# A six-layer decoder on one core: another split of the long convolution's matmuls, junk matmuls in the first group, weights loaded later, and all five orders rewritten

## The chip, the core and the metric

One NeuronCore of a Trainium2 chip runs the whole kernel in one launch. The metric is the device time in microseconds, as a median of repeated runs. Five engines work side by side, each through a fixed list of instructions of its own: TensorE (PE, matmuls, and PEld, its weight loads), VectorE (DVE), ScalarE (ACT), GpSimd (POOL) and SyncE (SP), which here issues every DMA. They wait for each other on semaphores.

## The reference, cut to what matters

Sixteen sequences of 128 positions with 256 channels pass six residual blocks, each followed by a layer norm without weights:

```python
x = _layernorm(x + _L0_attn_ref(x, qkv, o_proj, gamma, beta))        # single-head causal attention
x = _layernorm(x + _L0_xattn_ref(x, k, bias, ctx, ctx, 8))           # long convolution, below
x = _layernorm(x + _L0_ffn_ref(x, w1, g1, w2, g2, w3, g3))           # ternary FFN, quantised activations
x = _layernorm(x + _L1_attn_ref(x, Wr, Wk, Wv, Wo, decay, ...))      # recurrence with decay
x = _layernorm(x + _L1_xattn_ref(x, ctx, mask, Wq, bq, Wk, ...))     # 16-head cross attention, 4 key heads
x = _layernorm(x + _L1_ffn_ref(x, w_gating, w_linear))               # gated FFN in fp8
```

The part whose matmuls are changed is the long convolution. For each of 16 heads, all pairs of 8 by 8 channels are multiplied, convolved along the 256 channel positions with the head's taps `k`, multiplied by the context again and summed over one channel index:

```python
kv = vr[:, :, :, None, :] * x2r[:, :, None, :, :]
y = irfft(rfft(kv, n=2 * L) * rfft(k, n=2 * L))[..., :L]
y = y + kv * skip
out = einsum('bhijl,bhil->bhjl', y, x1r)
```

## The kernel before

**Tiling.** The 16 sequences go in 8 groups of two (`GB` = 2), so a tile has 128 partitions, two sequences and 256 channels. A group passes through "programs" named by a letter: `a` (attention and long convolution in `front`, and the last block in `ffn`), `c` (ternary FFN, and the recurrence in `recurrent`; for group 0 the recurrence is `r`), `q` (queries of the cross attention), `x` and `y` (its scores for the two sequences), `o` (its output product). `k` makes keys and values of the context for all groups ahead of their use and spills those of six groups to HBM; `s` is the set-up of the weights. Eight PSUM banks are dealt out to the stations: A0 and A1 to `a`, C0 and C1 to `c`, E0, E1, EQ, EY to the rest.

**Order.** Each program is a generator that yields between steps. `together` (line 296) walks a string of letters, one string for each engine in the table `ORDER`, and each letter lets its program emit one step. The strings are written out. So an engine takes its steps in just this order, and a step whose semaphore is late holds back all that stands behind it on its engine.

**Set-up.** Three ternary weights (w1T, w2T, w3T) and three fp8 weights (gate, up, lin) arrive in halves in staging tiles. For a ternary weight ACT sums absolute values (L569), PE adds them over partitions (L1078), DVE makes the mean (L756 to L758), ACT takes a tanh in place (L574) and DVE rounds (L762). w1T and w3T share two staging tiles, so w3T is loaded after the rounding of w1T. All loads are issued by SP in one queue. Keys need `w_xkv` (1 MB) and `bk` (256 KB), which are the semaphore `loaded_f`; they are the program `w` of SP, loaded ahead of w1T.

**Group 0 at the start.** `front` on PE: transposes of Z (L1089), the score factors (L1114), the values (L1095), scores (L1122); ACT takes the exponential (L607), PE transposes it (L1128), ACT copies it (L611), PE multiplies by V (L1133), DVE adds the residual and normalises into X (L818 to L793), PE transposes X (L1089), ACT copies this to XTA (L614), POOL makes the product SK with the context (L485), PE the skip matmul (L1141). Around these stand steps of `k` (L1292), which need only the context and `w_xkv`.

**The convolution.** Its eight units (L1142 to L1159) are pairs of `hq` (four heads) and `pair` (which two of the four). The convolution over 256 positions is a Toeplitz product in 128-blocks: the same taps make both halves of the output from both halves of the input (L1157, 256 columns), and the lower taps add input half 0 to output half 1 (L1158, 128 columns). DVE multiplies by the context (L841) and reduces (L845). An f32 matmul shows as two records.

**The end.** `ffn(g)` transposes X (L1089), multiplies into the two gate products (L1185), transposes the product (L1192) and multiplies down (L1199). For the last group `a_free` (line 227) makes it wait until `ffn` of group 6 has given its output (`nf_out`). After the last output product (L1371) `keep_clock(EQ, 56)` issues 56 small bf16 matmuls whose result nobody reads (L1101).

Of the kernel before, what the change touches and what calls it, by code (L numbers as in the profile page):

```python
# [6 lines left out]
P = 128  # L7
# [21 lines left out]
def build_decoder(nc, a):  # L29
# [4 lines left out]
    with ctx:  # L34
# [48 lines left out]
        xin, cnat, ccolA, ccolE = sb("xin", [GB, DIM]), sb("cnat", [GB, DIM]), sb("ccolA", [4, HALVES, GB, P // 4]), sb("ccolE", [HALVES, GB, P])  # L83
# [232 lines left out]
        def _(sp):  # L316
# [12 lines left out]
            def ctx_load(g):  # L329
# [3 lines left out]
                for k in range(HALVES):  # L333
                    for b in range(GB):
                        src = group(a["ctxT"], g)[b:b + 1, k * P:(k + 1) * P, :]
                        sp.dma_start(ccolA[:, :, k, b], src.rearrange("b p (q s) -> (b p) q s", q=4)).then_inc(sems["ctx_a"], 16)

            def by_k(w):
                return w.rearrange("(k p) n -> p k n", p=P)
# [9 lines left out]
            def set_up():  # L349
# [22 lines left out]
                for i, w in ((3, "gate"), (4, "up"), (5, "lin")):  # L372
                    yield
                    stage_load(i, w)

            def keys_weights():
                yield
                load("f", w_xkv[:], a["w_xkv"].rearrange("(k p) v n -> p k v n", p=P))
                load("f", bk[:], a["L1_xattn_bk"].partition_broadcast(P))

            def attention_weights():
# [5 lines left out]
                load("e", w_xo[:], by_k(a["L1_xattn_Wo"]))  # L387

# [51 lines left out]
            together(ORDER["sp"], s=set_up(), w=keys_weights(), t=attention_weights(), a=each_group(front), k=keys(), v=reloads(), o=each_group(store))  # L440
# [302 lines left out]
        def _(dve):  # L743
# [52 lines left out]
            def front(g):  # L796
# [37 lines left out]
                for u in range(8):  # L834
                    yield
                    hq, pair = u // 2, u % 2
# [3 lines left out]
                    cc = ccolA[:, hq].rearrange("p k b (h e i) -> p (k b h) e i", e=2, i=8)[:, :, pair]  # L840
                    sig(nc.vector.tensor_tensor(z, y, cc.unsqueeze(2).broadcast_to([P, HALVES * GB * 2, 8, 8]), ALU.mult), "b_z")  # L841
# [205 lines left out]
        def _(pe):  # L1047
# [55 lines left out]
            def front(g):  # L1103
# [19 lines left out]
                sig(ins, "a_sc")  # L1123
                yield
# [9 lines left out]
                sig(ins, "a_y")  # L1134
                yield
# [29 lines left out]
                sig(ins, "b_oT")  # L1165

# [222 lines left out]
        "ssasaakasakkakaasakksakkkkakkkkaakkakakakkskkkkkkkkkckcckckackkaakkakcakcckckkkakkararrarararakaarak"  # L1389
# [76 lines left out]
```

## Time and profile before

| | |
|---|---|
| median of 3 runs | 843.23 us (842.44 to 844.05) |
| the profiled execution | 842.44 us, of which the span from first to last instruction 840.4 us |
| PE busy | 95% of the span |
| DVE, ACT, POOL busy | 77%, 63%, 40% |
| DMA | 41.2 MB, most of it in the first 55 us |

The profile is one execution. A busy share is an average: PE is nearly full from about 180 us to 810 us, and has gaps at the start, between 120 and 180 us, and in the last 30 us. A record of PE covers its own pipeline, so successive records overlap; the distance between starts is what a matmul costs in a dense stretch.

### The profile page before, as it was taken

The numbers are of one execution on the slowest core, as the hardware profiler recorded it, in microseconds if no ns is written. First come the engines' busy times: TensorE is split into PE (matmuls) and PEld (weight loads), VectorE is DVE, ScalarE is ACT, GpSimd is POOL, SyncE is SP. The second block draws the span as 40 slices with busy tenths as digits, with TensorE's granted clock in tenths as the row PEclk, the third lists the DMA queues.
The fourth block names the chain that finished last, engine by engine and source line by source line (L and its number), as shares of the span: only waits on it lengthen the run. The fifth ranks groups of instructions, "written<-read, shape, count | busy, mean of one in ns | idle before, by whom it ended". The sixth has DMA issues, their size and how long they took to land.

```text
span 840.4 us, 13906 instructions
## 1 busy us (share of the span) xinstructions
PE 798.8 (95%) x4610; PEld 613.1 (73%) x4610; DVE 650.6 (77%) x1696; ACT 528.8 (63%) x1315; POOL 335.6 (40%) x419
## 2 busy tenths in 40 slices
PE   6898997899999999999999999999999999999984
PEld 5564666688878777876888768877788778877762
DVE  1778778797989787998878987898888877746553
ACT  3766723763565697448754697359834787669653
POOL 0786875264255214632434233722443142121200
PEclk9999999999999999999999999999999999999997
DMA  8986311001002000200101011000110000000000
GB/s 319 342 259 241 88 64 26 0 14 25 2 34 56 1 1 4 73 0 2 38 14 26 1 64 64 1 1 5 35 51 1 1 23 30 1 13 2 13 1 25
DMA packets 40517, 41.20 MB, mean 49 GB/s; under 512 B 19072, under 2 KB 34944, under 8 KB 40064
## 3 DMA queue, kind: packets, MB, share of 16 engines
q1 hardware_dynamic: 40448, 40.33, 14.9%
q8 instruction: 37, 0.61, 0.3%
q14 instruction: 32, 0.26, 0.1%
HBM read 31.93 MB, written 8.39 MB: 48 GB/s over the span
## 4 chain that ended last, share of the span: by engine, by line
PE 77%; DVE 9%; ACT 8%; issue 3%; POOL 2%; DMA 2%; SPq 0%; POOLq 0%; DVEq 0%; ACTq 0%
PE bank L1371 12%; PE bank L1332 10%; PE bank L1157 6%; PE bank L1350 6%; PE bank L1095 6%; PE bank L1360 5%; PE bank L1292 5%; PE bank L1185 3%; PE bank L1158 3%; PE bank L1225 3%; PE bank L1355 3%; PE bank L1089 2%; PE bank L1338 2%; PE bank L1238 2%; PE bank L1199 1%
## 5 line engine op out<-in xcount | busy, mean ns | idle before, releaser
L1332 PE MATMUL bank<-XTE,w_xq 128*128 128x256 f32 x512 | 122.0, 381 | 2.6 <-ACT QA L716 2.1
L724 ACT ACTIVATE S<-S,mx 128x128 f32<-128x128 f32 x256 | 99.4, 394 | 28.3 <-DVE mx L1026 28.0
L1371 PE MATMUL bank<-w_xo,OX 128*128 128x256 f32 x512 | 115.9, 379 | 0.0
L1332 PEld LDWEIGHTS bank<-XTE,w_xq 128*128 128x128 f32 x512 | 94.4, 190 | 20.4 <-issue 4.4
L1371 PEld LDWEIGHTS bank<-w_xo,OX 128*128 128x128 f32 x512 | 95.2, 190 | 12.2 <-issue 0.2
L1023 DVE SCALAR_TENSOR_TENSOR S<-bank,rq,xmask 128x128 f32<-128x128 f32 x256 | 71.5, 342 | 23.9 <-PE bank L1350 19.9
L715 ACT ACTIVATE QS<-bank,per_partition_sb 128x256 f32<-128x256 f32 x128 | 60.9, 475 | 28.4 <-PE bank L1332 28.2
L1157 PE MATMUL bank<-prod,taps_sb 128*128 128x256 f32 x256 | 77.6, 385 | 0.3 <-DVE Zc L841 0.3
L1350 PEld LDWEIGHTS bank<-KTX,QA 128*128 128x128 f32 x512 | 62.7, 191 | 11.5 <-issue 7.5
L1350 PE MATMUL bank<-KTX,QA 128*128 128x128 f32 x512 | 67.8, 279 | 2.2 <-ACT QA L716 1.7
L310 POOL TENSOR_TENSOR prod<-XTA,ccolA 128x256 f32<-128x256 f32 x96 | 59.1, 648 | 25.4 <-DVE prod L310 14.4
L1360 PE MATMUL bank<-PT,VX 128*128 128x512 f32 x128 | 64.9, 602 | 0.1
L716 ACT ACTIVATE QA<-bank,per_partition_sb 128x256 f32<-128x256 f32 x128 | 61.3, 479 | 0.0
L510 POOL TENSOR_TENSOR H<-H,g 128x1024 f32<-128x1024 f32 x16 | 38.0, 2374 | 57.1 <-ACT Q L660 57.1
L731 ACT ACTIVATE PT<-bank 128x512 f32<-128x512 f32 x64 | 37.7, 604 | 35.5 <-PE bank L1355 35.3
L456 POOL TENSOR_TENSOR rq<-vq,minus_half 128x8 f32<-128x8 f32 x32 | 54.2, 1694 | 2.7
L1158 PEld LDWEIGHTS bank<-prod,taps_sb 128*128 128x128 f32 x256 | 48.6, 190 | 6.6
L736 ACT ACTIVATE OX<-bank,bv_sb 128x512 f32<-128x512 f32 x64 | 42.9, 692 | 16.2 <-PE bank L1360 15.9
L1158 PE MATMUL bank<-prod,taps_sb 128*128 128x128 f32 x256 | 49.2, 274 | 0.0
L724 ACT ACTIVATION_READ_ACCUMULATOR S<-S,mx 128x1 f32 x256 | 49.1, 192 | 0.0
L841 DVE TENSOR_TENSOR Zc<-bank,ccolA 128x512 f32<-128x512 f32 x64 | 43.5, 680 | 6.7 <-PE bank L1158 6.5
L1030 DVE TENSOR_TENSOR S<-S,rs 128x512 f32<-128x512 f32 x64 | 45.6, 712 | 2.2
(231 smaller groups left out, 1749.2 us busy)
## 6 DMA issues: line engine op xcount, KB each, us to landing
keys_spilled<-KTX SPq DMA_DIRECT2D x6, 512.0 KB, 3.4
values_spilled<-VX SPq DMA_DIRECT2D x6, 512.0 KB, 4.4
KTX<-keys_spilled SPq DMA_DIRECT2D x6, 512.0 KB, 3.7
VX<-values_spilled SPq DMA_DIRECT2D x6, 512.0 KB, 4.6
xin<-in_x SPq DMA_DIRECT2D x8, 256.0 KB, 3.0
taps_sb<-in_taps SPq DMA_DIRECT2D x1, 2048.0 KB, 13.5
cnat<-in_ctx SPq DMA_DIRECT2D x8, 256.0 KB, 2.8
ccolA<-in_ctxT SPq DMA_DIRECT2D x32, 64.0 KB, 2.8
```

Source lines behind the costliest of these rows:

```text
L310: ins = eng.tensor_tensor(prod[:, hq % 2, k, b].rearrange("p (h j i) -> p h j i", i=CONV_CH, j=CONV_CH), v.unsqueeze(2).broadcast_to([P, 4 ...
L456: return gp.tensor_tensor(out, var, minus_half[:, 0:int(np.prod(var.shape[1:]))], ALU.pow)
L715: nc.scalar.activation(QS[:, h], q, ACT.Square, bias=bq[:, hh:hh + 1])
L716: ins = nc.scalar.activation(QA[:, n % 2, h], q, ACT.Identity, bias=bq[:, hh:hh + 1])
L724: ins = nc.scalar.activation(S[:, b, seq(h)], S[:, b, seq(h)], ACT.Exp, bias=mx[:, b, h:h + 1], accum_out=sm[:, b, h:h + 1])
L1023: ins = nc.vector.scalar_tensor_tensor(s3[:, h], EB[b][:, seq(h)], rq[:, n % 2, b * XGROUP + h:b * XGROUP + h + 1], xmask[:], ALU.mult, AL ...
L1157: nc.tensor.matmul(out[:, :, h], taps[:, hq * 4 + head, 0:P], mv_, start=True, stop=False, skip_group_check=True)
L1158: ins = nc.tensor.matmul(out[:, GB:, h], taps[:, hq * 4 + head, P:], mv_[:, :GB], start=False, stop=True, skip_group_check=True)
L1332: ins = nc.tensor.matmul(cols(EQ)[:, h], w_xq[:, k, hh * XDIM:(hh + 1) * XDIM], XTE[:, k], start=k == 0, stop=k == HALVES - 1)
L1350: ins = nc.tensor.matmul(EB[b][:, seq(h)], QA[:, n % 2, h, seq(b)], KTX[g % 2][:, b, n], start=True, stop=True)
L1360: sig(nc.tensor.matmul(EB[b][:], VX[g % 2][:, b, n * XDIM:(n + 1) * XDIM], PT[:, b], start=True, stop=True), f"e_o{b}")
L1371: ins = nc.tensor.matmul(rows(EY)[:, b], OX[:, h, b], w_xo[:, n * XGROUP + h], start=n == 0 and h == 0 and b == 0, stop=n == XKV - 1 and h ...
```

## The change

**Convolution.** A unit is now `hq` and `lb`, the half of the output positions, with all four heads. Half 0 takes four matmuls of 128 columns, half 1 eight. The products and the sums are the same; the tile `ccolA` is laid out with the half outermost, and DVE reads and writes contiguous pieces.

```diff
-                    out = (A0, A1)[u % 2][:].rearrange("p (m h n) -> p m h n", m=HALVES * GB, h=2)
-                    for h in range(2):
-                        head = pair + 2 * h
-                        mv_ = prod[:, hq % 2, :, :, head * 64:(head + 1) * 64].rearrange("p k b n -> p (k b) n")
-                        nc.tensor.matmul(out[:, :, h], taps[:, hq * 4 + head, 0:P], mv_, start=True, stop=False, skip_group_check=True)
-                        ins = nc.tensor.matmul(out[:, GB:, h], taps[:, hq * 4 + head, P:], mv_[:, :GB], start=False, stop=True, skip_group_check=True)
+                    out = (A0, A1)[u % 2][:].rearrange("p (b h n) -> p b h n", b=GB, h=4)
+                    for h in range(4):
+                        mv_ = prod[:, hq % 2, :, :, h * 64:(h + 1) * 64]
+                        if lb == 0:
+                            ins = nc.tensor.matmul(out[:, :, h], taps[:, hq * 4 + h, 0:P], mv_[:, 0], start=True, stop=True)
+                        else:
+                            nc.tensor.matmul(out[:, :, h], taps[:, hq * 4 + h, 0:P], mv_[:, 1], start=True, stop=False)
+                            ins = nc.tensor.matmul(out[:, :, h], taps[:, hq * 4 + h, P:], mv_[:, 0], start=False, stop=True)
...
-                    cc = ccolA[:, hq].rearrange("p k b (h e i) -> p (k b h) e i", e=2, i=8)[:, :, pair]
+                    cc = ccolA[:, lb, hq].rearrange("p b (h i) -> p (b h) i", i=8)
...
-                    turned = OT[:].rearrange("p k b (q h e j) -> p (k b) q h e j", q=4, h=2, e=2)[:, :, hq, :, pair]
-                    ins = nc.vector.tensor_reduce(turned, Zc[:, u % 2].rearrange("p (m h j i) -> p m h j i", m=HALVES * GB, h=2, i=8), AX, ALU.add)
+                    ins = nc.vector.tensor_reduce(OT[:, lb, :, hq * 32:(hq + 1) * 32],
+                                                  Zc[:, u % 2].rearrange("p (b q i) -> p b q i", b=GB, i=8), AX, ALU.add)
```

**Junk matmuls.** In group 0 only, PE issues 24 after the scores, 30 after the product with V, 24 after the skip matmul and 60 after the convolution's last transposes, 138 in all, into the bank EY:

```diff
                 sig(ins, "a_sc")
+                if g == 0:
+                    pe.wait_ge(sems["pool_const"], 2)
+                    keep_clock(EY, 24)
...
                 sig(ins, "a_y")
+                if g == 0:
+                    keep_clock(EY, 30)
...
+                if g == 0:
+                    keep_clock(EY, 24)
...
                 sig(ins, "b_oT")
+                if g == 0:
+                    keep_clock(EY, 60)
```

**Loads.** SP's programs `w` and `t` are gone; their loads are part of the set-up, behind w3T:

```diff
                 stage_load(2, "w3T")
-                for i, w in ((3, "gate"), (4, "up"), (5, "lin")):
-                    yield
-                    stage_load(i, w)
-
-            def keys_weights():
-                yield
+                load("f", bk[:], a["L1_xattn_bk"].partition_broadcast(P))
                 load("f", w_xkv[:], a["w_xkv"].rearrange("(k p) v n -> p k v n", p=P))
...
+                for i, w in ((3, "gate"), (4, "up"), (5, "lin")):
+                    yield
+                    stage_load(i, w)
```

**Orders.** All five strings are new; of PE's, the first and last lines:

```diff
-        "ssasaakasakkakaakasakksakkkkakkkkaakkakakakkskkkkkkkkkckcckckackkaakkakcakcckckkkakkararrarararakaarak"
+        "sassasasaaasakkakkakkkkkakaaskaaakakkkkkkkckccakkcacakkakkakckkckcakckkkkaraaaaaraararkakrkrkkkkkrkk"
...
-        "aaaaaaaaaaa"
+        "aoaaaaaaaaa"
```

What they move is shown at three places. First ACT's list for group 0. `stage` and `w_gv` are the set-up's tiles (tanh and absolute sums), S is the exponential of the scores, PT its transposed copy, KX keys. Before:

```order
L600 ACTIVATE QT<-bank 128x512
L603 ACTIVATE V<-bank 128x512
L607 ACTIVATE S,sm<-S,mx 128x128 x2
L611 ACTIVATE PT<-bank 128x256
L688 ACTIVATE KX<-bank 128x512
L574 ACTIVATE stage<-stage,inv_mean 128x1024 x2
L688 ACTIVATE KX<-bank 128x512
L614 ACTIVATE XTA<-bank 128x512
```

And now:

```order
L595 ACTIVATE QT<-bank 128x512
L598 ACTIVATE V<-bank 128x512
L569 ACTIVATE stage<-stage,inv_mean 128x1024 x2
L564 ACTIVATE w_gv,abs_sum<-stage 128x1024 x2
L602 ACTIVATE S,sm<-S,mx 128x128 x2
L569 ACTIVATE stage<-stage,inv_mean 128x1024 x2
L606 ACTIVATE PT<-bank 128x256
L564 ACTIVATE w_dn,abs_sum<-stage 128x1024 x2
L609 ACTIVATE XTA<-bank 128x512
```

The exponential now stands behind the tanh of w1T and the absolute sums of w2T, the copy PT behind the tanh of w2T, and XTA behind the absolute sums of w3T.

Second, PE's list over the same time, from the scores to the skip matmul. Before:

```order
L1122 MATMUL bank<-XTA,QT 128x128 x4
L1292 MATMUL bank<-w_xkv_sb,ccolE 128x512 x2
L1128 MATMUL bank<-ident,S 128x128 x2
L1078 MATMUL bank<-abs_sum,ones 128x1 x2
L1133 MATMUL bank<-V,PT 128x256 x2
L1292 MATMUL bank<-w_xkv_sb,ccolE 128x512 x4
L1089 MATMUL bank<-ident,X 128x128 x4
L1292 MATMUL bank<-w_xkv_sb,ccolE 128x512 x2
L1141 MATMUL bank<-SK,skip_w 128x512
```

And now:

```order
L1117 MATMUL bank<-XTA,QT 128x128 x4
L1096 MATMUL bank<-ident_bf 128x128 x24
L1073 MATMUL bank<-abs_sum,ones 128x1 x2
L1126 MATMUL bank<-ident,S 128x128 x2
L1131 MATMUL bank<-V,PT 128x256 x2
L1096 MATMUL bank<-ident_bf 128x128 x30
L1084 MATMUL bank<-ident,X 128x128 x4
L1073 MATMUL bank<-abs_sum,ones 128x1 x2
L1141 MATMUL bank<-SK,skip_w 128x512
L1096 MATMUL bank<-ident_bf 128x128 x24
L1298 MATMUL bank<-w_xkv_sb,ccolE 128x512 x4
```

Four steps of `k` (L1292, eight matmuls) stood ahead of the skip matmul; now none does, and junk matmuls stand in the gaps.

Third, PE's list around the last output product. G is the activated gate of group 6's `ffn`, A8T its transposed product, S and PT the scores of group 7. Before:

```order
L1371 MATMUL bank<-w_xo,OX 128x256 x8
L1101 MATMUL bank<-ident_bf 128x128 x56
L1192 MATMUL bank<-ident_bf,G 128x128 x16
L1199 MATMUL bank<-w_ln,A8T 128x256 x16
L1089 MATMUL bank<-ident,X 128x128 x4
```

And now:

```order
L1198 MATMUL bank<-ident_bf,G 128x128 x8
L1366 MATMUL bank<-PT,VX 128x512
L1205 MATMUL bank<-w_ln,A8T 128x256 x16
L1377 MATMUL bank<-w_xo,OX 128x256 x8
L1096 MATMUL bank<-ident_bf 128x128 x56
L1084 MATMUL bank<-ident,X 128x128 x4
```

The end of `ffn` of group 6 moved from behind the last output product to ahead of it. On ACT the gelu of group 6 (with its table load) now stands ahead of the last two copies PT.

## Rows read from the trace of the kernel before

**Rows 1.** The page, part 1: busy time, share of the span, instructions.

```profile
PE 798.8 (95%) x4610; PEld 613.1 (73%) x4610; DVE 650.6 (77%) x1696; ACT 528.8 (63%) x1315; POOL 335.6 (40%) x419
```

**Rows 2.** By stretch: length, busy PE, PEld, DVE, ACT, POOL; clock, DMA share, GB/s.

```profile
0.00:32.00 32.00, 22.31 (x92) 15.36 (x93) 10.49 (x29) 15.19 (x27) 7.50 (x16) 1.00 0.93 320
32.00:120.00 88.00, 85.46 (x362) 51.61 (x361) 67.07 (x225) 55.97 (x93) 71.16 (x65) 1.00 0.59 197
120.00:180.00 60.00, 52.63 (x313) 42.01 (x312) 50.49 (x132) 30.54 (x74) 28.86 (x36) 1.00 0.06 14
```

**Rows 3.** Timeline of SP's queue: start us, us, operation, tile.

```profile
7.89 0.56 SPq L319 DMA_DIRECT2D taps_sb<-in_taps  x1
...
10.50 11.49 SPq L336 DMA_DIRECT2D ccolA<-in_ctxT  x4
22.03 2.33 SPq L346 DMA_DIRECT2D stage<-in_w2T  x2
```

**Rows 4.** DMA issues: count, KB each, median us from issue to landing.

```profile
taps_sb<-in_taps SPq DMA_DIRECT2D x1, 2048.0 KB, 13.5
...
stage<-in_w2T SPq DMA_DIRECT2D x2, 512.0 KB, 4.7
```

**Rows 5.** Timeline of group 0's start on all engines: [idle before <-releaser].

```profile
15.91 1.04 ACT L569 ACTIVATE w_gv<-stage 128x1024 fp8e4<-128x1024 f32 x1
...
19.77 0.40 ACT L607 ACTIVATE S<-S,mx 128x128 f32<-128x128 f32 x1 [1.35 <-DVE mx L811]
...
21.24 0.38 ACT L611 ACTIVATE PT<-bank 128x256 f32<-128x256 f32 x1 [0.59 <-PE bank L1128]
...
22.16 2.19 ACT L574 ACTIVATE stage<-stage,inv_mean 128x1024 f32<-128x1024 f32 x2
...
22.64 3.60 PE L1292 MATMUL bank<-w_xkv_sb,ccolE 128*128 128x512 f32 x8
...
26.49 0.74 DVE L793 TENSOR_SCALAR X<-UA,mv_a,rstd_a 128x256 f32<-128x256 f32 x2 [0.92 <-POOL rstd_a L456]
...
27.30 1.65 POOL L485 TENSOR_TENSOR SK<-X,cnat 128x512 f32<-128x512 f32 x1 [0.85 <-DVE X L793]
...
30.45 1.12 PE L1141 MATMUL bank<-SK,skip_w 128*128 128x512 f32 x2 [0.80 <-POOL skip_w L475]
```

**Rows 6.** Timeline of PE: two units of the convolution, then f32 matmuls of 128 columns.

```profile
192.51 0.60 PE L1157 MATMUL bank<-prod,taps_sb 128*128 128x256 f32 x2
...
193.82 3.62 PE L1095 MATMUL bank<-w_rkv_sb,XTC 128*128 128x256 f32 x16
...
782.25 1.95 PE L1350 MATMUL bank<-KTX,QA 128*128 128x128 f32 x16
784.08 1.99 PE L1332 MATMUL bank<-XTE,w_xq 128*128 128x256 f32 x8
```

**Rows 7.** Timeline of the last 35 us, with the clock of one stretch below.

```profile
807.02 1.28 ACT L635 ACT_TABLE_LOAD   x1
808.31 2.00 ACT L635 ACTIVATE G<-G 128x1024 bf16<-128x1024 bf16 x2
...
809.66 3.29 PE L1101 MATMUL bank<-ident_bf 128*128 128x128 bf16 x56
810.08 0.68 DVE L1036 TENSOR_TENSOR UE<-X,bank 128x512 f32<-128x512 f32 x1
...
813.44 0.73 DVE L793 TENSOR_SCALAR X<-UE,mv_e,rstd_e 128x256 f32<-128x256 f32 x2 [0.93 <-POOL rstd_e L456]
...
814.68 1.95 PE L1199 MATMUL bank<-w_ln,A8T 128*128 128x256 fp8e4 x16 [0.84 <-ACT A8T L640]
...
820.83 1.09 PE L1089 MATMUL bank<-ident,X 128*128 128x128 f32 x4 [4.20 <-issue]
...
822.89 5.12 PE L1185 MATMUL bank<-w_gf,X 128*128 128x512 fp8e4 x16 [0.97 <-ACT X L620]
...
823.00:825.00 2.00, 2.00 (x6) 0.63 (x5) 0.21 (x1) 0.21 (x1) 0.00 (x0) 0.50 0.00 0
```

More of the change, by code:

```diff
@@ L82, in build_decoder @@
         X = [sb(f"X{i}", [GB, DIM]) for i in range(XBUF)]
-        xin, cnat, ccolA, ccolE = sb("xin", [GB, DIM]), sb("cnat", [GB, DIM]), sb("ccolA", [4, HALVES, GB, P // 4]), sb("ccolE", [HALVES, GB, P])
+        xin, cnat, ccolA, ccolE = sb("xin", [GB, DIM]), sb("cnat", [GB, DIM]), sb("ccolA", [HALVES, 4, GB, P // 4]), sb("ccolE", [HALVES, GB, P])
         stats, mv, veps, rstd = ({s: sb(f"{n}_{s}", w) for s in "aceg"} for n, w in (
@@ L308, in products @@
                     v = XTA[:, k, seq(b)][:, heads].rearrange("p (h i) -> p h i", i=CONV_CH)
-                    w = ccolA[:, hq, k, b].rearrange("p (h j) -> p h j", j=CONV_CH)
+                    w = ccolA[:, k, hq, b].rearrange("p (h j) -> p h j", j=CONV_CH)
                     ins = eng.tensor_tensor(prod[:, hq % 2, k, b].rearrange("p (h j i) -> p h j i", i=CONV_CH, j=CONV_CH),
@@ L335, in ctx_load @@
                         src = group(a["ctxT"], g)[b:b + 1, k * P:(k + 1) * P, :]
-                        sp.dma_start(ccolA[:, :, k, b], src.rearrange("b p (q s) -> (b p) q s", q=4)).then_inc(sems["ctx_a"], 16)
+                        sp.dma_start(ccolA[:, k, :, b], src.rearrange("b p (q s) -> (b p) q s", q=4)).then_inc(sems["ctx_a"], 16)
             def by_k(w):
@@ L438, in store @@
                 sp.dma_start(group(a["out"], g).rearrange("b p d -> p b d"), X[g % XBUF][:]).then_inc(sems[f"stored{g % XBUF}"], 16)
-            together(ORDER["sp"], s=set_up(), w=keys_weights(), t=attention_weights(), a=each_group(front), k=keys(), v=reloads(), o=each_group(store))
+            together(ORDER["sp"], s=set_up(), a=each_group(front), k=keys(), v=reloads(), o=each_group(store))
             assert n_loads == for_group
@@ L835, in front @@
                     yield
-                    hq, pair = u // 2, u % 2
+                    hq, lb = u // 2, u % 2
                     dve.wait_ge(sems["b_yps"], nth(g, 8, u))
@@ L1141, in front @@
                 sig(nc.tensor.matmul(A1[:], skip_w[:], SK[:].rearrange("p b d -> p (b d)"), start=True, stop=True), "b_skip")
+                if g == 0:
+                    keep_clock(EY, 24)
                 for u in range(8):
                     yield
-                    hq, pair = u // 2, u % 2
+                    hq, lb = u // 2, u % 2
                     if hq == 0:
@@ L1397 @@
+        "caqaccqaxayxacyoaaqaaxyqxqcxocqyxycyaqaqcaxqyxacqaoqycxaqxayxaccacaaqaaxaaqoxcyaqxcccayaxcacyaqacoya"
+        "xyaxaqacyqcocqqcxyqycxaqyaaxoyaqycacxccyxqoxcaaqcaaqcaaaaaacqxcyacqxyxyaoacayxqaxyqaxqycocqaaxaacqxc"
+        "qyxcyqayaaoaxcaxqyccqacxayqayacacocacaxqxcyacaxacqyxqyaqoaqayxyqcyqcxocqyaxcqycxqyxqoayqxcyqxcaccyox"
+        "cqccycyxayaxcaxcocqyaxqyxyqxoaqayqxyaqyxaxqoqayxqyqxayxoaqayxqyxyqxaoqyxqxyqyxaqoxayqaxyaxyaoxyaxaya"
+        "aoaaaaaaaaa"
     ),
     "dve": (
[L1399 removed]
@@ L1405 @@
-        "xayxoaqayaxoyxaqyxayxqaxyxayaaaaoaoaaaaaaaaaaaa"
+        "aasssasssassaaasssaksaasaasakaaaaaaaaaaaakascacakccccaaccccakaccacaaaaaaaakaaaaraaaarararkararacrckr"
+        "aacacacaacccaaqaccaxayaqcaacaaacayaaacxaccacyqcxcyaxacacqcycayxxaacyacqxycaaxcaccaaccaaaaqxcaoacaaac"
+        "yaaaxacaocayccxacycxyqcaccacqaxaayxcayacaaqayxcxyacccaaccyaxqyaaccaaaaaacaaaaaaaaaaoxaccaocycacayacx"
+        "qcaaaccxaacyaxyqaxcaycyacaqxccacxcacaqaaxaaaayaaaaxaacaaaacyacoaoxqacxccacacyacyacaacccaaqycaxcyxaca"
@@ new lines @@
+        "aqcqccqccqcqycqxccyxyxyxqyqyxacqaxayaxcyaqcyqxcxayccxcqcyqcxxyccxcqcyccxqxyayxayxaqcxayqyaacqxacayqc"
+        "xqycxyacyxaacaqaxycqxcyccyacycycxqcaqaxyaxaayaxyaacqxqxycxcyyqaxcqycaqcaxaycacqxcqxaycxccxyxqqxyccxc"
+        "aayaayaxaqycxaayqccycqxcqycxqcyaxayacacyxacccyxqxyqcaxccqqxyxyxayayxaqcxayqaacxcaaxqycqccxqycyacxaaa"
+        "caxyccqcxqayycxcycxqxyxqyqyxcaqyxyccqayxcqccyxqcyxcyaqxycaqxcccayxaycxccyyxaxqxyaqyxyxqyxaqyayxaxqqa"
+        "xyqayxayxaqyxqyxyaxqxyqxyyxqaxyqaxyaxyaaxyaxyaayxaaaaaaaa"
```

35 lines of the change are left out of this document (10 added, 25 removed).

## The prediction, made before the changed kernel was run

> **What bounds the kernel.** I read the busy shares first [rows 1]: PE is busy for 95% of the span, every other engine for 77% or less, so PE's work and PE's gaps make the time. The busy time by stretch then says where the gaps are [rows 2]. PE lacks 9.7 us in the first 32 us (most of it before the first weights are there, which stays as it is), 2.5 us in the next 88, and 7.4 us between 120 and 180 us, where the steps of `k` have run out and group 0 starts its queries. Behind that it is nearly full until the last output product at 809.7 us. What follows is a chain of single steps with PE half idle [rows 7]. Such a kernel has two ways to lose: work put into PE's list, and steps of `k` (filler that waits for almost nothing) taken out of a gap and done later, since the dense stretch behind grows by what the gap did not take. It gains by filling the gap at 120 to 180 us and by a shorter end.
>
> **The start: the loads.** `w_xkv` (1 MB), `bk` (256 KB) and the first two pieces of `ccolE` (128 KB each) no longer stand ahead of w1T. That is 1.57 MB, at the 320 GB/s of the first 32 us [rows 2] 4.9 us. SP hung in the four issues of `ccolA` for 11.5 us, until just after the taps had landed at 7.89 + 13.5 = 21.4 us [rows 3, 4], so the queue was full and moves up with the bytes. w2T is then issued at 22.03 - 4.9 = 17.1 us instead of 22.03; its second half goes out about 1.2 us later and lands 4.7 us after that [rows 4], at 23.0 us.
>
> **The start: ACT's list.** What counts is not when loads land but what now waits for them. Before, the exponential of group 0 ran at 19.77 us after 1.35 us of idle time [rows 5]. Now a tanh pair (2.19 us) and the two absolute sums of w2T (1.04 us each) stand ahead of it. Even with all data there this costs 4.3 - 1.35 = 2.9 us. With w2T landing at 23.0 us the sums end at 24.1 and the exponential starts at 24.2, 4.4 us late; it ends at 25.1. The tanh of w2T comes next. It needs the mean, for which PE and DVE took 1.1 us ahead of the tanh at 22.16 in the old list, so it runs from 25.3 to 27.5, and PT is copied at 27.55 instead of 21.24: 6.3 us late (not under 4.5 by the instruction times alone). X moves with it, from 26.49 to 32.8 us, SK starts 0.8 us behind X as before and takes 1.65 us [rows 5]. Here 1.4 us come back: before, the skip matmul at 30.45 us waited not for SK, which ended at 28.95, but for POOL's `skip_w` behind it; that is now made earlier. The skip matmul runs at 35.3 us, 4.9 us late. The absolute sums of w3T stand ahead of XTA on ACT; w3T should land near 32 us, just in time, and if it is 2 us late XTA is too.
>
> **The start: PE's list.** Before, PE did four steps of `k` ahead of the skip matmul; two of them take 3.60 us with drain [rows 5], so four are 6.9 us of work. Now none is done by then. Of the junk matmuls 54 lie ahead of the skip matmul and cost nothing, as PE waits for ACT there. The other 84 (24 and 60) stand in a row with steps of `k` that could run: 56 of them took 3.29 us [rows 7], so 84 cost 4.7 us. Behind at the skip matmul, all counted: 4.9 + 6.9 + 4.7 = **16.5 us**. Bounds: 11.5 (4.5 - 1.4 late, and the last 60 junk matmuls in a gap after all, then with small change) to 20 (w2T and w_xkv later by 3 us).
>
> **Clock.** PE will wait more than 4 us twice before the skip matmul. In the old trace a 4.2 us gap ahead of 820.83 us was followed by a granted clock of 0.50 (1.2 GHz), and the 16 matmuls at 822.89 us took 5.12 us where full speed gives 3.6 [rows 7]. The junk matmuls shorten the gaps but do not close them. Half speed doubles the transposes, the product with V and the skip matmul on the chain, some 2.4 us, and perhaps the first steps of `k`. Bounds 0 (the junk holds the clock) and 5; I take **2**.
>
> **The convolution.** Columns are the same, 768 per unit on average, but 96 records of 128 columns per group stand for 32 of 256 and 32 of 128. An old unit takes 193.82 - 192.51 = 1.31 us; 16 records of 128 columns take 784.08 - 782.25 = 1.83 us, or 0.114 each [rows 6], so 12 records 1.37 us. Over 64 units that is 3.8 us more; by columns alone it is 0. I take **2**, between them, since a third of the old unit is made of 128-column records already. DVE has the same instructions over the same elements, at no cost either way; it has gaps around them.
> Here the Trainium skill speaks against the change: TensorE: Matmul & The Clock Gate, in Part 3, lets weight loads overlap running matmuls only when they go to other row groups, and puts a load of 128 columns at about 107 ns (LDWEIGHTS section). By that rule 256 added loads would add 27 us, an estimate from that page. The trace disagrees: 16 loads and 16 matmuls in 1.83 us leave room for one of the two only.
>
> **Between 32 and 300 us.** The steps of `k` that the start did not do are now available where 9.9 us of gaps were [rows 2]; the new list has them in the recurrence of group 0, and puts convolution units of group 2 between its first queries. ACT's staged copies of gate, up and lin stand closer together and can cost some of it back. Of the 9.9 us I take **6** back; bounds 2 and 9.9.
>
> **The end.** Before, the transposes of group 7 at 820.83 us came 11.2 us after the last output product, since `ffn` of group 6 was finished between and `a_free` waits for it. Now only the norm stands there: it took from 810.08 to 814.17 us [rows 7], and DVE is busy with group 6 for some 0.5 us more, so 5.0 us: 6.2 gained. The gap is then short enough for the clock to hold: 1.5 us more at the matmuls of 5.12 us. Against it, PE does the end of group 6 (1.95 us with drain, and 16 transposes at 3.29 / 56 us, 0.9) ahead of the product: 2.6 lost. And ACT makes the table load and gelu of group 6 (1.28 + 2.00 us [rows 7]) before it copies the last PT; 0.8 of the 3.3 us is hidden, 2.5 lost. Together **2.6** gained; bounds 0 and 5.5.
>
> **The sum.** Against the profiled execution, 842.44 us with 2.0 us around its span: 842.4 + 16.5 + 2 + 2 - 6 - 2.6 = 854.3. That execution was the fastest of three and 0.8 us under the median, so the forecast is **855.1 us**.
>
> **Rivals.**
> *The deferred filler is all recovered.* The price of the start is real only while PE is the bound behind it. If the gaps of 9.9 us close wholly, the start is 11.5 us behind, the clock holds, the new 128-column matmuls cost nothing and the end gains 5.5, the sum is 842.4 + 11.5 - 9.9 - 5.5 + 0.8 = 839. It is faster from the point at which gaps and end together give back more than the start lost. For it: the old gap at 120 to 180 us. Against: it needs every term at its best end. 5%.
> *About even.* One term less lucky, 842 to 845: 6%.
> *The junk is hidden.* If the 60 junk matmuls fall into a wait for keys, 3.3 us less; with more recovered, 845 to 850: 17%.
> *ACT becomes the bound of the set-up.* Gate, up and lin reuse two staging tiles, so each load starts after the copies of the one before and takes about 5 us, while ACT's list has only one or two key copies between; PE's steps of `k` then wait for ACT. Two such waits of 3 to 4 us, with the clock at 0.50 for longer, give 860 to 867: 15%.
> *The weight loads show.* A rule like the one above would show as units of the convolution near twice as long: 64 units by up to 0.8 us, 50 us, near 900. The rows speak against it: 1%.
> *My forecast,* 850 to 860: 56%.
>
> **Chances and range.** A measurement of this kernel can tell about 0.2% from no change, so faster means under 841.5 and slower over 844.9. Faster 0.05, same 0.06, slower 0.89. The range that leaves out 2 in 10 is 846 to 863.
>
> **What would show it.** In the new profile: PT's first copy near 27.5 us and the skip matmul near 35 us, not 21.2 and 30.5; no step of `k` on PE before about 36 us; a clock under 1.00 between 20 and 40 us; PE gaps between 120 and 180 us of 1 to 5 us instead of 7.4; units of the convolution of 0.9 and 1.8 us in turn; the last group's transposes about 5 us after the last output product, and a wait of about 2.5 us on the last PT. The forecast is wrong if w2T is there before 20 us and ACT's list flows, if the gaps at 120 to 180 us stay, or if the long middle, which I took as equally dense in both lists, has new waits of its own: its 600 us are long enough that 1% there is 6 us.

## The result: 2.7% slower, and the profile after

| | before | after |
|---|---|---|
| median | 843.37 us (842.44 to 844.05) | 866.55 us (865.15 to 867.22) |
| the profiled execution, its span | 842.44, 840.4 us | 863.91, 861.4 us |
| mean granted clock | 0.993 | 0.989 |

The ratio is 1.0266, 95% interval 1.0249 to 1.0284: 23.2 us more, where the prediction had 11.9. The time lies above its range (846 to 863). The changed kernel ran 24 times in all, from 862.9 to 868.1 us with a median of 865.6, so differences of 1 us from its 866.55 say little. The profiled execution is 2.6 us under the median: its trace accounts for 21.0 us of the 23.2.

The page of the changed kernel, part 1, and its busy time by stretch (columns as in [rows 2]):

```profile
PE 813.6 (94%) x5004; PEld 632.2 (73%) x5004; DVE 650.6 (76%) x1696; ACT 529.4 (61%) x1315; POOL 328.4 (38%) x419
```

```profile
0.00:32.00 32.00, 14.87 (x91) 13.48 (x92) 7.65 (x21) 14.96 (x26) 2.79 (x13) 0.87 0.93 305
32.00:120.00 88.00, 85.77 (x465) 54.65 (x465) 58.85 (x191) 49.60 (x81) 56.86 (x57) 0.97 0.52 179
120.00:180.00 60.00, 56.04 (x318) 42.04 (x316) 49.49 (x146) 25.03 (x51) 39.91 (x44) 1.00 0.15 49
```

PE now lacks 17.1 us in the first 32 us, where it lacked 9.7 [rows 2], and this at a lower clock; between 120 and 180 us it lacks 4.0 instead of 7.4. The rest is not in these rows. To see where the time goes I matched the traces by equal work: each record of PE counts what its form takes in a dense stretch, junk left out, and the lag is the difference of the times at which two kernels have done the same sum. A lag that grows says that PE was slower there. Only its growth counts: two executions can differ by 1 us before they come to any edit (the first step of `k` at 18.58, 18.88 and 19.62 us in the kernel before and in two variants of its last 30 us, below).

```
us of the kernel before:    42    75   115   186   278   382   541   695   745   807
changed kernel behind:    15.8  18.7  20.1  15.9  16.3  18.5  17.6  21.6  22.7  27.3   end 21.0
```

So there are four parts: some 20 us at the start, 4 back by 186 us, 6 to 7 lost in the long middle, and a few back at the very end (behind 745 us the two orders differ in what is done first).

The start, on all engines, in the timeline of the changed kernel:

```profile
8.70 10.42 SPq L336 DMA_DIRECT2D ccolA<-in_ctxT  x4
...
19.17 1.69 SPq L346 DMA_DIRECT2D stage<-in_w2T  x2
...
25.15 1.06 ACT L564 ACTIVATE w_gv<-stage 128x1024 fp8e4<-128x1024 f32 x1 [4.86 <-DMA stage<-in_w2T]
...
27.24 0.39 ACT L602 ACTIVATE S<-S,mx 128x128 f32<-128x128 f32 x1
...
28.45 0.43 SPq L319 DMA_DIRECT2D w_xkv_sb<-in_w_xkv  x1
...
31.17 0.36 ACT L606 ACTIVATE PT<-bank 128x256 f32<-128x256 f32 x1
...
31.59 2.08 PE L1131 MATMUL bank<-V,PT 128*128 128x256 f32 x4 [2.60 <-ACT PT L606]
...
33.45 3.41 PE L1096 MATMUL bank<-ident_bf 128*128 128x128 bf16 x30
...
37.03 0.73 DVE L788 TENSOR_SCALAR X<-UA,mv_a,rstd_a 128x256 f32<-128x256 f32 x2 [1.28 <-POOL rstd_a L451]
...
39.26 1.10 PE L1141 MATMUL bank<-SK,skip_w 128*128 128x512 f32 x2 [0.44 <-POOL SK L480]
...
41.53 3.65 PE L1298 MATMUL bank<-w_xkv_sb,ccolE 128*128 128x512 f32 x8
```

Before, `w_xkv` had been issued far ahead of this:

```profile
4.97 0.47 SPq L319 DMA_DIRECT2D w_xkv_sb<-in_w_xkv  x1
```

These answer to [rows 3] and [rows 5]: ACT stands still for 4.86 us for w2T with the exponential behind it (19.77 before, 27.24 now), PT comes 9.9 us late, the skip matmul 8.8.

Two units of the convolution in dense stretches, for [rows 6]:

```profile
61.58 1.06 PE L1159 MATMUL bank<-prod,taps_sb 128*128 128x128 f32 x8
62.47 0.38 PE L1078 MATMUL bank<-ident,dscale 128*128 128x128 f32 x2
...
64.41 0.39 PE L1161 MATMUL bank<-prod,taps_sb 128*128 128x128 f32 x2
...
66.19 1.06 PE L1159 MATMUL bank<-prod,taps_sb 128*128 128x128 f32 x8
```

A unit of four products takes 0.89 us, one of eight 1.78. And the end, for [rows 7]:

```profile
827.36 1.28 ACT L630 ACT_TABLE_LOAD   x1
...
828.65 2.00 ACT L630 ACTIVATE G<-G 128x1024 bf16<-128x1024 bf16 x2
...
830.56 1.06 ACT L726 ACTIVATE PT<-bank 128x512 f32<-128x512 f32 x2
...
835.26 3.62 PE L1377 MATMUL bank<-w_xo,OX 128*128 128x256 f32 x16
...
838.72 3.29 PE L1096 MATMUL bank<-ident_bf 128*128 128x128 bf16 x56
...
843.44 0.63 PE L1084 MATMUL bank<-ident,X 128*128 128x128 f32 x4 [1.43 <-DVE X L788]
...
845.04 3.61 PE L1191 MATMUL bank<-w_gf,X 128*128 128x512 fp8e4 x16 [0.97 <-ACT X L615]
```

From the last output product's end to the last transposes it is 4.7 us instead of 11.2, and the 16 matmuls behind them run at 2.4 GHz.

### The profile page after: what moved, and what is told of

Same layout as the page of the kernel before. It is cut to its first block, busy times and chain, and to the rows that moved or that the text cites. A ratio compares the mean times of both kernels' runs of the same rounds, so it can differ in the third digit from the quotient of the medians.

```text
span 861.4 us, 14691 instructions
## 1 busy us (share of the span) xinstructions
PE 813.6 (94%) x5004; PEld 632.2 (73%) x5004; DVE 650.6 (76%) x1696; ACT 529.4 (61%) x1315; POOL 328.4 (38%) x419
## 4 chain that ended last, share of the span: by engine, by line
PE 75%; ACT 10%; DVE 8%; SPq 2%; POOL 2%; issue 2%; DMA 1%; POOLq 0%; DVEq 0%; ACTq 0%
PE bank L1338 11%; PE bank L1377 10%; PE bank L1356 6%; PE bank L1090 6%; PE bank L1298 6%; PE bank L1366 5%; PE bank L1161 3%; PE bank L1159 3%; PE bank L1162 3%; PE bank L1361 2%; PE bank L1231 2%; PE bank L1191 2%; PE bank L1344 2%; PE bank L1244 2%; ACT S L719 2%
## 5 line engine op out<-in xcount | busy, mean ns | idle before, releaser
L1356 PEld LDWEIGHTS bank<-KTX,QA 128*128 128x128 f32 x512 | 62.5, 191 | 11.2 <-issue 9.1
L836 DVE TENSOR_TENSOR Zc<-bank,ccolA 128x512 f32<-128x512 f32 x64 | 43.7, 682 | 11.9 <-PE bank L1159 6.9
L1161 PE MATMUL bank<-prod,taps_sb 128*128 128x128 f32 x256 | 49.9, 277 | 0.1
L1162 PE MATMUL bank<-prod,taps_sb 128*128 128x128 f32 x256 | 49.5, 275 | 0.0
L450 POOL TENSOR_SCALAR vq<-SSQ 128x8 f32<-128x8 f32 x32 | 9.1, 285 | 102.8 <-DVE SSQ L1009 101.2
```

What stands on the lines that cost most here:

```text
L1161: nc.tensor.matmul(out[:, :, h], taps[:, hq * 4 + h, 0:P], mv_[:, 1], start=True, stop=False)
L1162: ins = nc.tensor.matmul(out[:, :, h], taps[:, hq * 4 + h, P:], mv_[:, 0], start=False, stop=True)
L1356: ins = nc.tensor.matmul(EB[b][:, seq(h)], QA[:, n % 2, h, seq(b)], KTX[g % 2][:, b, n], start=True, stop=True)
```

## The experiments

Each was timed in five rounds beside the kernel before, whose median was 843.3 to 843.8 us in these sessions. "New" and "old" order mean the strings of the changed kernel and of the kernel before. They were cut where both have the same number of steps of each letter behind them, on each engine: once behind the fourth output product (some 265 us), once behind the 25th (some 700 us).

### The convolution alone

The change's hunks on the convolution and `ccolA`, nothing else.

> The kernel before, with only the new split of the convolution (one unit of 4 products over a block of keys, one of 8, for two units of 4, 256 and 128 columns) and the new layout of ccolA; every order and load as before. Theory one, the prediction's term: the 256 added weight loads show in part, +2 us in all; the records of the changed kernel make it smaller, a pair of units takes 0.89 + 1.78 = 2.67 us against 2 x 1.31 = 2.62 before, so 32 pairs give +1.6 us, 845.0 us. Rival: columns alone count, and the time is the same, 843.4. Third: the loads show wholly, a unit of 8 takes over 2.2 us and the time is over 860.

846.49 us (845.64 to 847.04), ratio 1.0031 (1.0019 to 1.0043): **+2.7 us**. Not nothing, and near the 2 of the prediction. The estimate of 27 us, which the prediction had worked out from the Trainium skill (TensorE: Matmul & The Clock Gate, Part 3, on row groups), is a factor of ten too high. The same Part, on the mechanism, also lets PE pull a weight load ahead of running matmuls where it goes to a background buffer; the rows above, 0.22 us for a product with its load, agree with that.

### Three stretches of the order, each by itself

```diff
 # start_new: loads, junk and convolution new as well
-old[:265 us] + old[265:700] + old[700:]
+new[:265 us] + old[265:700] + old[700:]
 # mid_new: all else old
+old[:265 us] + new[265:700] + old[700:]
 # tail_new: all else old
+old[:265 us] + old[265:700] + new[700:]
```

> The changed kernel's loads, junk matmuls and new convolution, its order up to where PE has issued four output products (about 265 us), and from there on the order of before, on every engine. Theory one: each stretch costs what the traces show it to lose. Matched by equal work of PE, the changed kernel stands 16 us behind at 265 us; with 1.2 us for the convolution behind that, 843.4 + 16.2 + 1.2 = 861 us. Rival: the 6 us by which it drifts further behind between 275 and 700 us come of the late start too (buffers and loads out of step), and this kernel loses them as well: 867 us. Second rival: the start is repaid later, since PE was not the only bound: under 857.

862.05 us (860.57 to 863.12), ratio 1.0214 (1.0199 to 1.0230). The new start costs 862.05 - 846.49 = **15.6 us** beside the convolution. Its lag is 17.1 us at 186 us and still 18.2 us at 807 us: the old middle does not drift behind the new start. The first theory holds; the drift is not the start's doing.

> The kernel before, with the changed kernel's order of the steps between the fourth and the 25th output product alone (about 265 to 700 us); old convolution, no junk matmuls of group 0, loads as before. Theory one: the new middle is less dense by itself. The changed kernel goes from 16.2 to 22.7 us behind there, of which the convolution is 1.1, so 843.4 + 5.4 = 848.8 us. Rival: the middle is as good as the old one and the drift comes of the start, so the time stays within 843 to 844.5, as the prediction took it.

860.43 us (859.24 to 861.37), ratio 1.0196 (1.0180 to 1.0211), far over 848.8. The lags tell why:

```
us of the kernel before:   278   382   541   643   695   720   807
mid_new behind:            1.3   4.9   4.4   6.8   8.2  16.6  17.8
tail_new behind:           1.6   1.6   1.7   1.7   1.8   7.8  14.1
```

Two things are added. Up to the cut at 700 us the new middle loses **6.9 us** (1.3 to 8.2), near the 5.4 expected. Then 8.4 us go within 25 us at the seam itself. The windows of this kernel over the middle and over the seam, and in a fence of its own the middle of the kernel before:

```profile
275.00:700.00 425.00, 415.56 (x2470) 325.23 (x2469) 352.32 (x880) 279.38 (x730) 153.92 (x206) 1.00 0.07 20
700.00:730.00 30.00, 25.12 (x158) 21.40 (x155) 21.08 (x62) 19.59 (x52) 7.55 (x9) 0.96 0.08 29
```

```profile
275.00:700.00 425.00, 419.14 (x2516) 329.96 (x2515) 356.51 (x893) 283.47 (x735) 159.19 (x210) 1.00 0.07 21
```

PE lacks 3.6 us more in the middle than before, in many waits of 0.2 to 0.9 us for ACT's QA, DVE's X and S. The other 3.3 us are no missing busy time, since a record covers its own pipeline. The distances between starts show them: over what each form takes in a dense stretch, 40 starts of the new middle come 0.1 to 0.2 us late (5.0 us in all), of the old one 18 (2.0 us). At the seam PE lacks 4.9 us of 30.

> The kernel before, with the changed kernel's order of the steps behind the 25th output product alone (about 700 us to the end). Theory one: between equal work at 700 us and the end the changed kernel goes from 22.7 to 21.0 us behind with 0.2 for the convolution, so this one gains 1.9 us: 841.5. By the prediction's term it gains 2.6: 840.8. Rival: the gain of the shorter end (it stands 22.5 us behind the last output product where before had 30.7) is whole and what is lost ahead of it comes of other things: up to 8 us, 836 to 838.

852.33 us (851.70 to 853.53), ratio 1.0104 (1.0091 to 1.0117): slower, where both theories had it faster. It loses 6.0 us at the same seam, and so says nothing on the end. The likely reason is that the same count of steps on every engine is not the same moment on every engine; no run tests this. The next run has no seam at 700 us.

### Old start, new rest

```diff
-new[:265 us] + new[265:]      # loads and junk of the change
+old[:265 us] + new[265:]      # loads as before, no junk in group 0
```

> Loads and order of before, without junk matmuls of group 0, up to the fourth output product (about 265 us), from there on the order of the changed kernel on every engine; new convolution throughout. Theory one: stretches add up where their seam is clean. 843.4 + 2.7 for the convolution (846.5 measured) + 6.9 for the new middle (the run with it alone went from 1.3 to 8.2 us behind between 265 and 690 us) - 2 for the new end = 851 us. Rival: the new end is worth nothing or costs, as in the run with it alone, and the time is 853 to 858. Second rival: the new middle is only poor behind a foreign start and costs nothing here: under 847.

851.86 us (850.84 to 852.88), ratio 1.0099 (1.0086 to 1.0112), 0.9 off the sum. Behind the convolution's 846.49 it is 5.4 us for middle and end together. With 6.9 for the middle the end gives back **1.5 us**; but that is a remainder. By the changed kernel's own lags (16.3 to 21.6 between 278 and 695 us) the middle costs 5.3, some 1 us of convolution in it, and by that the end gives back nothing or costs up to 1 us. What the times show is 2.7 for the convolution, 15.6 for the start and 5.4 for the rest: 23.7 us, against 23.2 measured. The small late starts of the middle are in this trace too (40 of them, 4.9 us) and in the changed kernel's (41, 5.0 us).

### Inside the start: ACT's list and the load of `w_xkv`

In the strings, for group 0 on ACT (PE and DVE alike): the steps `a` of the exponential and of PT go ahead of the steps `s` of w2T.

```diff
-"sassaassasasaskks..."
+"sassaasaasasskkss..."
```

> The changed kernel with one thing moved at its start, on PE, VectorE and ScalarE: group 0's exponential, the copy of PT, the product with V, X and the skip matmul stand ahead of the absolute sums, mean and tanh of w2T, as in the kernel before; loads, junk matmuls and all else as changed. Theory one: ACT's list made the start late. The exponential, ready at 19.5 us and run at 27.24, follows the tanh at 20.3; PT is copied near 21.5 instead of 31.17, the skip matmul runs near 30 instead of 39.3, at full clock. The first step of k, 41.5 before, is then held by w_xkv, which is issued at 28.45 and cannot land before about 33.5: the gain is 6 to 8 us of the start, of which the gap at 120 to 180 us takes one back, so 859.5 to 861 us. Rival: the loads made it late. The steps behind the skip matmul wait for w_xkv and w3T all the same, the first step of k stays at 38 us or later, and the time falls by 3 us or less, 863.5 or more.

864.17 us (863.05 to 864.41), ratio 1.0243 (1.0230 to 1.0256): 2.4 us less, so the rival is right on the time. (Its interval overlaps that of the changed kernel; from the median of 24 executions it would be 1.4 us less.) PE's timeline of this run:

```profile
23.69 1.13 PE L1131 MATMUL bank<-V,PT 128*128 128x256 f32 x4 [0.47 <-ACT PT L606]
...
30.51 2.05 PE L1141 MATMUL bank<-SK,skip_w 128*128 128x512 f32 x2 [0.44 <-POOL SK L480]
...
37.03 5.26 PE L1298 MATMUL bank<-w_xkv_sb,ccolE 128*128 128x512 f32 x8 [2.68 <-DMA w_xkv_sb<-in_w_xkv]
```

The skip matmul moved from 39.26 to 30.51, as theory one had it, but the first step of `k` only from 41.53 to 37.03: it now waits for `w_xkv`, a gate that the prediction names in its upper bound only, and runs at less than full clock. So the loads were put back ahead of w1T as well, and out of their place behind w3T:

```diff
+                load("f", bk[:], a["L1_xattn_bk"].partition_broadcast(P))
+                load("f", w_xkv[:], a["w_xkv"].rearrange("(k p) v n -> p k v n", p=P))
                 stage_load(0, "w1T")
```

> The run with group 0's attention ahead on ACT, PE and VectorE, and besides the loads of bk and w_xkv back ahead of w1T; w2T and w3T then come 1.25 MB later. Theory one: the start had two gates in a row, ACT's list and w_xkv. With both gone the first step of k stands behind the skip matmul and its junk, near 34 to 35 us instead of 37.03, and the first eight matmuls run at 2.4 GHz (3.65 us instead of 5.26): 3 to 4 us less than the 864.2 with ACT's list alone, 860 to 861. Rival: what w_xkv gains w2T and w3T lose, 1.25 MB at 310 GB/s or 4 us later, and the steps behind wait for them: 863.5 or more.

861.33 us (860.75 to 862.84), ratio 1.0211 (1.0195 to 1.0227). The median is 2.8 us lower and near what theory one expected, but the mechanism is not its own: the first step of `k` was to run near 34 to 35 us and ran at 38.30. The profiled executions of the two runs have the same span (860.7 and 860.9 us) and nearly the same lag at 42 us (13.0 and 12.9); one is the fastest of its run, the other the slowest. So it is not shown where the 2.8 us come from. The timeline says what took the place of `w_xkv`:

```profile
22.77 2.74 PE L1096 MATMUL bank<-ident_bf 128*128 128x128 bf16 x24 [3.86 <-POOL skip_w L470]
...
31.58 1.06 ACT L564 ACTIVATE w_gv<-stage 128x1024 fp8e4<-128x1024 f32 x1 [5.22 <-DMA stage<-in_w2T]
...
38.30 3.65 PE L1298 MATMUL bank<-w_xkv_sb,ccolE 128*128 128x512 f32 x8
```

The junk matmuls wait for POOL's constants, which need the taps, now 3.9 us late, with the transposes of the exponential behind them on PE; w2T comes at 31.58. Both single repairs leave 13 of the 16 us at 42 us. Only the whole old start (851.86) takes the 15 us back, the four steps of `k` ahead of the skip matmul among them. Those four alone were not tried, and so the inner division of the start's 15.6 us stays open.

### The junk matmuls

```diff
 # no_junk: all four groups gone, with the wait ahead of the first; no_last60: only the last
-                    pe.wait_ge(sems["pool_const"], 2)
-                    keep_clock(EY, 24)
-                    keep_clock(EY, 30)
-                    keep_clock(EY, 24)
-                    keep_clock(EY, 60)
```

> The changed kernel without its 138 junk matmuls of group 0. Theory one, the prediction's term: the 84 behind the skip matmul stand in a row with work and cost their own time (24 took 1.50 us, 60 about 3.4), the other 54 nothing; some of the 4.9 us is lost in a gap that closes anyway and half a microsecond by a lower clock before the first step of k: 862 us, 4 to 5 less. Rival: the junk earns its place, since without it the clock stays at 1.2 GHz over the skip matmul, the first steps of k and more (8 matmuls 7.2 us instead of 3.65), and the time is 865 or more.

868.56 us (867.97 to 869.61), ratio 1.0299 (1.0285 to 1.0312): **2.0 us slower without them** (3.0 from the median of 24). The first eight matmuls of `k` take longer, as the rival had it:

```profile
41.69 4.71 PE L1289 MATMUL bank<-w_xkv_sb,ccolE 128*128 128x512 f32 x8
```

But the larger part came later, where the last 60 had stood; so they alone were taken out:

> The changed kernel without the last 60 of its junk matmuls (those behind the transposes to oT of group 0). The prediction had them in a row with steps that could run, at 3.3 us. Theory one, from the run without any junk: they stand ahead of a wait that comes anyway. There PE waited 1.4 us for VX and 3.1 us for QQ where the changed kernel had the junk, so the time stays at 866.5, within 0.7. Rival one, the prediction: 863.2. Rival two: without them the clock falls in the wait of 3.1 us, and the time is 868.

870.89 us (870.35 to 871.31), ratio 1.0322 (1.0308 to 1.0337): **4.3 us slower**, past rival two. The timeline of PE, DVE and POOL in this run, and its window:

```profile
72.19 0.61 PE L1168 MATMUL bank<-ident,OT 128*128 128x128 f32 x4
...
77.76 1.14 PE L1309 MATMUL bank<-ident,QS 128*128 128x128 f32 x8 [1.52 <-ACT VX L689]
...
83.24 3.22 DVE L893 TENSOR_SCALAR UG<-UG,fac 128x256 f32<-128x256 f32 x4
83.67 2.38 POOL L524 TENSOR_TENSOR QS<-QS,bk_sb 128x1024 f32<-128x1024 f32 x1 [0.27 <-ACT QS L683]
...
87.52 1.03 PE L1214 MATMUL bank<-ident_bf,QQ 128*128 128x128 bf16 x8 [2.85 <-DVE QQ L896]
88.35 3.72 PE L1296 MATMUL bank<-w_xkv_sb,XTE 128*128 128x512 f32 x4
```

```profile
80.00:100.00 20.00, 16.92 (x60) 8.95 (x59) 12.51 (x40) 9.34 (x16) 10.78 (x10) 0.83 0.18 67
```

The same places in the changed kernel:

```profile
70.81 0.61 PE L1168 MATMUL bank<-ident,OT 128*128 128x128 f32 x4
71.25 3.51 PE L1096 MATMUL bank<-ident_bf 128*128 128x128 bf16 x60
...
82.32 1.14 DVE L893 TENSOR_SCALAR UG<-UG,fac 128x256 f32<-128x256 f32 x4
...
83.99 2.67 POOL L524 TENSOR_TENSOR QS<-QS,bk_sb 128x1024 f32<-128x1024 f32 x1 [1.51 <-ACT QS L683]
84.38 2.76 DVE L788 TENSOR_SCALAR Z<-xin,mv_a,rstd_a 128x256 f32<-128x256 f32 x2
...
84.84 0.61 PE L1216 MATMUL bank<-ident_bf,QQ 128*128 128x128 bf16 x8
85.28 1.94 PE L1298 MATMUL bank<-w_xkv_sb,XTE 128*128 128x512 f32 x4
```

Counted from the transposes of OT, which stand ahead of the junk (70.81 and 72.19 us), the changed kernel starts its product with XTE after 8.80 us (at 79.61) and this run after 7.09 (at 79.28). So a wait for VX, 1.52 us here, hides half of the 3.4 us of junk. The other half is more than paid back behind it. Here PE waits 2.85 us for QQ, and the clock falls (0.83 over 20 us, against 1.00 in the changed kernel): four matmuls take 3.72 us instead of 1.94.

A part of that wait is a collision. POOL's L524, which hangs on that product, stands 1.7 us closer to the transposes here and falls on DVE's four instructions of L893, which take 3.22 us instead of 1.14, with QQ behind them. In the changed kernel it falls on L788 (two instructions, 2.76 us instead of 0.73), and PE does not wait for these. How the 4.3 us divide between clock and collision is not shown. Nor is it explained why the run without any junk is 2.3 us faster than this one; its clock over the same 20 us is 0.91.

### The end of the kernel before

The rows on the end pointed at a gain that neither kernel has. PE's 4.20 us of idle time ahead of 820.83 [rows 7] were first filled with 68 junk matmuls:

```diff
             def ffn(g):
                 yield
+                if g == GROUPS - 1:
+                    keep_clock(EQ, 68)
                 a_free(pe, "ffn", g)
```

> The kernel before with 68 junk matmuls (128 columns, bf16, into a bank that is free) ahead of the last group's transposes, where PE was idle for 4.2 us. Theory one: the clock stays at 2.4 GHz, the four transposes take 0.65 us instead of 1.09 and the 16 matmuls behind them 3.6 instead of 5.12, so the end comes 2 us earlier: 841.4 us. Rival: the row of junk ends after the transposes are ready and costs what it overhangs, or the clock falls for another reason: 843 or more.

842.09 us (841.12 to 845.55), ratio 0.9982 (0.9971 to 0.9994), 1.5 us faster; the 16 matmuls take 3.61 us. Then the wait itself was changed, in `a_free`, for groups 5 to 7 (junk left out). `f_yu` is signalled by the sum UA, right behind the last copy out of the banks:

```diff
-                    eng.wait_ge(sems["nf_out"], nth(g - 1))
+                    eng.wait_ge(sems["f_yu"], nth(g - 1, GB, GB - 1))
```

> The kernel before with one wait changed: the last groups' transposes wait for UA of the group before (f_yu, the last reading of the banks that they write) and not for its norm's end (nf_out). Theory one: the idle time of PE ahead of the last transposes, 4.2 us, comes of that wait alone. UA is done at 817.55 us, where the transposes ran at 820.83, so they run 3.2 us earlier; PE's idle time shrinks to 1 us, so that the clock holds and the two steps behind it give back another 2 us: 843.6 - 5 = 838.5. Rival: VectorE, which has the norm of group 6 between, or the norm of group 7 itself, is late next, and only the clock's part or nothing comes back: 841.5 to 843.6.

839.30 us (838.77 to 842.22), ratio 0.9952 (0.9937 to 0.9967): 4.3 us faster, 0.8 short of theory one. The transposes run right behind UA, but the clock fell all the same, behind gaps of 0.84, 1.02 and 0.97 us:

```profile
815.07 1.95 PE L1199 MATMUL bank<-w_ln,A8T 128*128 128x256 fp8e4 x16 [0.84 <-ACT A8T L640]
...
818.04 0.63 PE L1089 MATMUL bank<-ident,X 128*128 128x128 f32 x4 [1.02 <-issue]
819.65 5.30 PE L1185 MATMUL bank<-w_gf,X 128*128 128x512 fp8e4 x16 [0.97 <-ACT X L620]
```

So, on top of the changed wait, 12, 16 and 14 junk matmuls were put into the three short gaps: behind the transposes of G of group 6, ahead of the last transposes and behind them.

```diff
+                if g == GROUPS - 2:
+                    keep_clock(EQ, 12)
...
+                if g == GROUPS - 1:
+                    keep_clock(EQ, 16)
                 a_free(pe, "ffn", g)
...
                 transpose_rows(X[g % XBUF], A0, "f_xT")
+                if g == GROUPS - 1:
+                    keep_clock(EQ, 14)
```

> The kernel before with the wait on UA instead of the norm's end (839.3 us alone) and with 42 junk matmuls in PE's three short gaps about it: 12 behind the transposes of G of group 6 (0.84 us idle), 16 ahead of the last group's transposes (1.02 us idle) and 14 behind them (0.97 us idle). Theory one: the clock fell in the run with the wait alone since these gaps lie close together; with them filled it holds, the 16 matmuls of w_gf take 3.6 us instead of 5.30, and the time is 837.6 us. Rival: the junk before the gaps overhangs, or the clock falls all the same, and the time is 839 to 840.

838.86 us (838.72 to 841.64), ratio 0.9945 (0.9926 to 0.9965), the lowest median of all, 0.5% under the kernel before and 3.2% under the changed one, though its interval overlaps that of the changed wait alone. The clock held:

```profile
820.71 3.61 PE L1189 MATMUL bank<-w_gf,X 128*128 128x512 fp8e4 x16 [0.20 <-ACT X L620]
```

The matmuls take 1.7 us less, and the stretch from the last output product to the end is 1.4 us shorter in the profiled executions (25.9 us from 811.10, 27.3 from 810.04). The median fell by 0.4 only. In the profile the rest is gone before any edited line runs: its first step of `k` starts 0.7 us later, its last output product ends 1.1 us later. Why is not shown.

## Why the prediction was wrong, step by step

The forecast had 11.9 us, the parts measured add up to 23.7. The missing 11.8 are 6.9 in the middle, 3.1 at the start, 1.1 at the end and 0.7 in the convolution.

**The long middle** is the step that failed most. "I took as equally dense in both lists" was a choice without a row behind it, and it was named as what could break the forecast ("1% there is 6 us"). The new middle costs 6.9 us by the lag of `mid_new`, which has the old start, and 5.3 by that of the changed kernel, some 1 us of convolution included: small waits and late starts of PE that no term stood for.

**The start** was put at 16.5 + 2, of which 6 were to come back: 12.5 us net. It measured 15.6. Four steps of it missed.
- Loads: w2T was to be issued at 17.1 us, since 1.57 MB stood no longer ahead. SP was free at 19.12; the queue moved up by 2.9 us, not 4.9. The sums of w2T ended at 27.2 us, not 24.1, and with the half clock of the product with V (2.08 us for 1.13) the skip matmul ran at 39.26, not 35.3. That is 8.8 us late, where the prediction had 4.9 and with its 2 for the clock 6.9.
- Keys: the steps of `k` were taken as ready behind the skip matmul. `exp_first` shows that the named chain was one of two gates: with it repaired, the first step of `k` moved by 4.5 us only, since `w_xkv` held it, and the time by 2.4 us.
- Junk: 84 matmuls were put at 4.7 us (its own row, 3.29 / 56 each, gives 4.9), "in a row with steps of `k` that could run". The last 60 stand half in the wait for VX, and without them the clock falls behind; taking them out costs 4.3 us. The rival "the junk is hidden" was nearer on this term, though not on the time.
- Recovery: 6 us were to come back by 300 us; by lag 4.2 did, between 115 and 186 us, and PE's missing time at 120 to 180 us fell from 7.4 to 4.0.

**The convolution** was put at 2 us and measured 2.7, inside its bounds.

**The clock**: a share under 1.00 between 20 and 40 us came as named (0.66 over these 20 us). The first steps of `k` ran at full speed behind the junk (3.65 us).

**The end** was put at 2.6 us gained, with 5.0 us between product and transposes, a clock that holds, and gelu ahead of PT. The gap was 4.7 us, and PT was copied at 830.56 behind the gelu. The named wait of 2.5 us on PT is not there; PE waited 0.81 us for S and 1.57 for G instead, about as long. The clock held (3.61), but that was in part luck: in `no_last60`, with the same gaps of PE, the same 16 matmuls took 5.30. Net it lies between 1.5 gained and 1 lost, as said above, and so below the 2.6.

**Rivals.** The time lies where "ACT becomes the bound of the set-up" put it, at 860 to 867, but its mechanism isn't in the trace: between 40 and 300 us no wait of PE is longer than 1.2 us. It was the middle and the dearer start that brought the time there.

## What to carry to other kernels

A list of steps that is written out is tuned as a whole: before you call a long stretch equal, match the two lists' work in it and price the small waits, since 4 to 7 us were lost in pieces of under 1 us, and pieces of two such lists can lose 6 to 8 us at a seam though every count fits. Filler beside a chain costs nothing only if the chain is late anyway, so look at what PE would wait for behind it before you charge junk matmuls at their own length. And read what a wait guards: moving one from a norm's end to the sum right behind the bank's last reader was worth 4.3 us, where filling the same gap with junk matmuls gave 1.5.

## What the runs showed of the hardware that I had not expected

- One DVE instruction can take six or seven times its time beside one of POOL. Of L893's four in `no_last60`, three took 0.35 us each and the third, started at 83.77 us, took 2.43, while POOL's L524 ran from 83.67 to 86.05. In the changed kernel the same POOL instruction (83.99 to 86.66) hit one of L788's two: 2.44 us instead of 0.41. The Trainium skill (SBUF — State Buffer, on its two separate sides) has the port pair of the two held as an exclusive lock for a whole instruction; by that rule the loser waits for the other's end. The traces agree: the two slow instructions end at 86.20 and 86.82 us, each 0.15 us behind POOL's.
- Three waits of 0.8 to 1.0 us, 2 us and less of work between them, stood ahead of a granted clock of 0.69 over 820 to 825 us in `end_wait` (16 matmuls in 5.30 us); with 42 junk matmuls in the gaps it was 1.00. But each is one execution, and the gaps alone do not decide it: behind the same waits of 1.43 and 0.97 us the 16 matmuls took 3.61 us in the changed kernel and 5.30 in `no_last60` and `tail_new`.
- 256 more records, each with its weight load of 128 columns, cost 2.7 us in all, some 11 ns each, with the columns unchanged.
